# A decoder layer on one core: cross scores and maxima as four 32-column tiles, and a new order of all work

**Profile.** The page is one execution under the profiler, slowest core; times in us unless marked ns, Lnnn a source line. Parts: engine busy times, 40 slices in busy tenths (PEclk is TensorE's granted clock), DMA queues, the critical chain, the costliest instruction groups (busy, mean ns, idle before and its releaser), DMA issues.

```text
span 1299.3 us, 18802 instructions
## 1 busy us (share of the span) xinstructions
PE 1107.9 (85%) x6838; PEld 403.5 (31%) x6838; DVE 869.6 (67%) x2026; ACT 711.0 (55%) x784; POOL 160.3 (12%) x261
## 2 busy tenths in 40 slices
PE   6528888899999999999999999999999998312980
PEld 4313332322322223433343333433343313211550
DVE  5955747377778878887877877777877712584330
ACT  0004667578677776676766777677766784100110
POOL 2202422111111001000000000100001000004123
PEclk9868899899999999999999999999999998555996
DMA  5581313501010000122213000110011000762981
GB/s 180 104 128 42 86 53 57 147 13 54 13 46 29 14 14 14 45 63 82 78 50 115 13 26 27 49 26 26 14 46 42 13 2 13 260 168 63 321 266 17
DMA packets 85101, 91.60 MB, mean 71 GB/s; under 512 B 20513, under 2 KB 77537, under 8 KB 85009
## 3 DMA queue, kind: packets, MB, share of 16 engines
q1 hardware_dynamic: 78504, 81.35, 22.5%
q10 hardware_dynamic: 4584, 6.88, 1.7%
q0 software_dynamic: 1920, 2.16, 1.1%
HBM read 74.73 MB, written 15.63 MB: 70 GB/s over the span
## 4 chain that ended last, share of the span: by engine, by line
PE 73%; DMA 7%; DVE 6%; issue 3%; ACT 3%; POOL 1%; ACTq 0%; DVEq 0%; POOLq 0%; SPq 0%
PE po L1418 25%; PE scores L1398 20%; PE g L1505 16%; PE g L1491 3%; ACT probs L969 3%; DMA out<-self_region,idx_scatter 2%; DMA out<-wo_sb,idx_scatter 1%; PE g L1481 1%; PE g L1464 1%; PE g L1497 1%; PE g L1569 1%; DMA out<-wxq_sb,idx_scatter 1%; PE g L1455 1%; DVE mx L1202 1%; DMA self_region<-line_d 1%
## 5 line engine op out<-in xcount | busy, mean ns | idle before, releaser
L969 ACT ACTIVATE probs<-scores 128x1024 f32<-128x1024 f32 (+2 forms) x736 | 681.2, 968 | 355.7 <-PE scores L1398 352.3
L1202 DVE TENSOR_REDUCE mx<-g 128x1 f32<-128x400 f32 (+1 forms) x1024 | 522.3, 568 | 130.8 <-PE g L1505 128.8
L1505 PE MATMUL g<-cross_region,even_region 96*128 96x400 bf16 (+1 forms) x1024 | 282.1, 339 | 4.7 <-issue 4.6
L1398 PE MATMUL scores<-even_region,cross_region 99*128 99x512 bf16 (+1 forms) x832 | 246.1, 380 | 1.6 <-ACT probs L969 1.0
L1418 PE MATMUL po<-probs,cross_region 128*32 128x512 f32 (+1 forms) x1664 | 221.7, 604 | 0.4 <-ACT probs L969 0.4
L1505 PEld LDWEIGHTS g<-cross_region,even_region 96*128 96x128 bf16 x1024 | 85.9, 97 | 257.4 <-DVE mx L1202 180.1
L1418 PE MATMUL po<-probs,self_region 128*32 128x512 f32 (+3 forms) x1280 | 154.7, 557 | 5.5 <-POOL probs L918 4.9
L1398 PE MATMUL scores<-self_region 36*128 36x512 bf16 (+3 forms) x640 | 111.0, 361 | 20.1 <-ACT probs L969 10.2
L1398 PEld LDWEIGHTS scores<-even_region,cross_region 99*128 99x128 bf16 (+1 forms) x832 | 72.0, 99 | 125.0 <-ACT probs L969 68.1
L886 POOL TENSOR_TENSOR rstd<-mv,half 128x1 f32<-128x1 f32 x48 | 27.1, 564 | 608.7 <-DVE mv L1043 608.3
L918 POOL TENSOR_SCALAR_AFFINE_SELECT probs<-probs 128x256 f32<-128x256 f32 x128 | 59.1, 468 | 233.0 <-ACT probs L969 232.2
(11 more groups left out here) (202 smaller groups left out, 839.3 us busy)
## 6 DMA issues: line engine op xcount, KB each, us to landing
cross_region<-in_w SPq DMA_DIRECT2D x16, 1024.0 KB, 12.4
even_region<-xq_d SPq DMA_DIRECT2D x192, 64.0 KB, 2.3
self_region<-in_w ACTq DMA_DIRECT2D x6, 1024.0 KB, 6.6
self_region<-in_w SPq DMA_DIRECT2D x6, 1024.0 KB, 12.7
cross_region<-xk_d SPq DMA_DIRECT2D x24, 200.1 KB, 10.7
xb<-in_x SPq DMA_DIRECT2D x32, 128.0 KB, 3.0
xb<-x_d SPq DMA_DIRECT2D x32, 128.0 KB, 2.2
probs<-in_w SPq DMA_DIRECT2D x4, 1024.0 KB, 12.3
```

Source lines behind the costliest of these rows:

```text
L969: act.activation(probs[0:rows, s % 4, :, off:], ps[s % 2][0:rows, :, off:], ACT.Exp, scale=LSCALE if QUADS[n][0] == "self" else 1.0).then_ ...
L1202: dve.reduce_max(mx[:, k % 2, b, h, c:c + 1], g[:, 0:n_keys], AX_X).then_inc(g_free, 1)
L1398: mm = pe.matmul(ps[s % 2][0:rows, a, off:], lhs, rhs, start=True, stop=True)
L1505: mm = pe.matmul(g[:, 0:n_keys], q_max[k % 2][0:NS * DH, h, b * P:(b + 1) * P], k_cross[0:NS * DH, 4 * (k % 4) + h, start:start + n_keys], ...
```

**Old kernel.**

| | before |
|---|---|
| median of three runs | 1300.19 us |
| the profiled execution, its own time | 1301.11 us |
| its span, first to last instruction | 1299.3 us |
| mean granted TensorE clock | 0.928 |
| TensorE busy (matmul) | 1107.9 us, 85% |
| VectorE busy | 869.6 us, 67% |
| ScalarE busy | 711.0 us, 55% |
| matmul records | 6838 |
| maxima (line 1505), matmul, 1024 records | 282.1 us busy |
| cross scores (line 1398), 832 records | 246.1 us busy |
| cross value products (line 1418), 1664 records | 221.7 us busy |
| first self scores / first maximum / first cross scores | 100.82 / 248.14 / 503.20 us |
| last maximum / last value product | 1040.89 / 1088.59 us |

**Reference program.**

```
x = x + self_attention(layernorm(x))
x = x + cross_attention(layernorm(x), ctx)
x = x + mixture_of_experts(layernorm(x))
```

**Change tried.** It does two things.

1. The matmul of a cross score (128 keys by 512 queries for one head) is issued as four matmuls with a stationary operand of 32 keys each, into the four quarters of the same PSUM buffer; the last block, of 65 keys, as three of 32, 32 and 1. The matmul of a maximum (128 queries by 400 keys) is issued as four of 32 queries. The moving operand is the same for all four. The numbers that are computed are the same, and so are all other instructions of these steps.
2. The planner's account of time is changed, and with it the order of all work. `place()` adds 0.11 us whenever a step on TensorE has another shape than the one before, and the steps' own costs are lowered in turn. DMA becomes an entry of its own: a step that starts a transfer takes SP's issue time, and the transfer then takes its time on "DMA" one after the other. The table `W` has new numbers, with own weights for context, line and `x` steps as long as the lines of the second query tile are not loaded.

```diff
-W = dict(hungry=0.8769, fed=0.006, act_near=0.5998, max=1.197, max_ahead=0.0252, max_from=74.04,
...
+W = dict(start=0.252, hungry=2.38, fed=0.0138, act_near=0.2601, max=2.2344, max_ahead=0.05, max_from=72.59,
...
-    free = dict.fromkeys(("PE", "DVE", "ACT", "POOL", "SP"), 0.0)
-    LAG, LAND = 0.15, 2.3
+    free = dict.fromkeys(("PE", "DVE", "ACT", "POOL", "SP", "DMA"), 0.0)
+    free["shape"] = ""
+    LAG, LAND, SWITCH = 0.15, 2.3, 0.11
...
-            out = [("PE", 0.14 + 0.86 * self_share(n), before, ("pv", n), LAG)]
+            out = [("PE", 0.01 + 0.86 * self_share(n), before, ("pv", n), LAG)]
...
-            return [("ACT" if j == 0 and side else "SP", 5.3, before, ("lines_in", j, side), 6.0)]
+            return [("ACT" if j == 0 and side else "SP", 5.3, before, ("lines_asked", j, side), 0.0),
+                    ("DMA", 4.0, [("lines_asked", j, side)], ("lines_in", j, side), LAND)]
...
-            return [("SP", 2.8, before, ("keys", step[1]), 9.0)]
+            return [("SP", 2.8, before, ("keys_asked", step[1]), 0.0),
+                    ("DMA", 10.0, [("keys_asked", step[1])], ("keys", step[1]), LAND)]
...
         here, then, new = dict(free), [], {}
+        shape = "columns" if step[0] in ("pv", "max") else "whole"
+        if step[0] == "scores":
+            shape = "rows" if quads[step[1]][0] == "self" else "columns"
         for engine, us, before, event, lag in work(step):
...
             start = max(ready, here[engine])
+            if engine == "PE":
+                us += SWITCH * (here["shape"] != shape)
+                here["shape"] = shape
...
+        early = ("lines_in", 1, 1) not in at
+        if early and name in ("ctx", "lines", "x"):
+            return W["early_" + name]
...
                     else:
-                        lhs = k_cross[0:NS * DH + 3, h, i * P:i * P + rows]
                         rhs = q_scores[g % 2][0:NS * DH + 3, h % 4, :]
+                        for c in range(0, rows, 32):
+                            n_keys = min(32, rows - c)
+                            mm = pe.matmul(ps[s % 2][c:c + n_keys, a, :],
+                                           k_cross[0:NS * DH + 3, h, i * P + c:i * P + c + n_keys], rhs,
+                                           start=True, stop=True)
+                        continue
...
-                    mm = pe.matmul(g[:, 0:n_keys], q_max[k % 2][0:NS * DH, h, b * P:(b + 1) * P],
-                                   k_cross[0:NS * DH, 4 * (k % 4) + h, start:start + n_keys], start=True, stop=True)
+                    for q in range(0, P, 32):
+                        mm = pe.matmul(g[q:q + 32, 0:n_keys], q_max[k % 2][0:NS * DH, h, b * P + q:b * P + q + 32],
+                                       k_cross[0:NS * DH, 4 * (k % 4) + h, start:start + n_keys],
+                                       start=True, stop=True)
```

More of the change, by code:

```diff
@@ L69 @@
 NS = len(Q_SLOTS)
-W = dict(hungry=0.8769, fed=0.006, act_near=0.5998, max=1.197, max_ahead=0.0252, max_from=74.04,
-         max_end=19.49, prep=1.8742, x=0.571, lines=4.5, ctx=1.0613, keys=0.3123, ones=0.0115, query=0.0473,
-         weights=0.014, start=0.05, late=4.4478)
+W = dict(start=0.252, hungry=2.38, fed=0.0138, act_near=0.2601, max=2.2344, max_ahead=0.05, max_from=72.59,
+         max_end=8.352, prep=0.7203, x=0.8092, lines=0.6125, ctx=1.4858, keys=0.045, early_ctx=0.2835,
+         early_lines=9.408, early_x=5.6, ones=0.756, query=0.294, weights=0.003, late=1.5249)
 def build_plan():
@@ L186, in work @@
             w = self_share(n)
-            out = [("PE", 0.06 + (0.28 if k == "self" else 0.39) * w, start + [("exp", s - 2)], ("scores", s), LAG),
+            out = [("PE", 0.05 + (0.22 if k == "self" else 0.39) * w, start + [("exp", s - 2)], ("scores", s), LAG),
                    ("ACT", 0.17 + 0.86 * w, [("scores", s), ("pv", (s - 4) // 2)], ("exp", s), LAG)]
@@ L230, in work @@
             out = [("DVE", 0.45, before, ("norm", u), LAG)]
-            return out + [("SP", 0.6, [("norm", u)], ("xn_stored", u), LAND)] if what == "cross" else out
+            return out + [("SP", 0.6, [("norm", u)], ("xn_asked", u), 0.0),
+                          ("DMA", 0.5, [("xn_asked", u)], ("xn_stored", u), LAND)] if what == "cross" else out
         if kind == "x_turn":
             u = step[3]
-            return [("PE", 0.35, [("norm", u)] + bank, ("x_turn_pe", u), LAG),
+            return [("PE", 0.24, [("norm", u)] + bank, ("x_turn_pe", u), LAG),
                     ("DVE", 0.46, [("x_turn_pe", u)], ("x_turn", u), LAG)]
@@ L298, in work @@
                 out += [("DVE", 0.85, [], ("var", u), LAG), ("POOL", 0.55, [("var", u)], ("rstd", u), LAG)]
-            return out + [("SP", 0.6, [("join", u)], ("stored", u), LAND)]
+            return out + [("SP", 0.6, [("join", u)], ("x_out", u), 0.0), ("DMA", 0.5, [("x_out", u)], ("stored", u), LAND)]
         if kind == "gate":
-            return [("PE", 0.4, [("x_turn", loads_of["cross", step[1]])] + bank, ("gate_pe", step[1]), LAG),
+            return [("PE", 0.36, [("x_turn", loads_of["cross", step[1]])] + bank, ("gate_pe", step[1]), LAG),
                     ("DVE", 0.15, [("gate_pe", step[1])], step, LAG)]
@@ L313, in work @@
             before = [("qm", k)] + [("keys", k)] * (k < 4) if (b, h, c) == (0, 0, 0) else []
-            return [("PE", 0.18, before + bank, ("max_pe", *step[1:]), LAG),
+            return [("PE", 0.175, before + bank, ("max_pe", *step[1:]), LAG),
                     ("DVE", 0.5, [("max_pe", *step[1:])], step, LAG)]
```

25 lines of the change are left out of this document (14 added, 11 removed).

**After the run.** The kernel now needs 4.7% less time.

The changed kernel takes **1241.12 us** (median of four runs, 1235.94 to 1244.24); the kernel before took 1301.04 us beside it (1299.46 to 1303.36). The ratio is 0.9534, with a 95% interval of 0.9497 to 0.9571. The forecast was 1242 us. The profiled execution took 1242.35 us, with a span of 1240.6.

What follows compares the result with a forecast made beforehand. TensorE was taken to bound the kernel between first and last maximum. Terms -17.3 - 30.8 - 3 + 4 - 11 = -58 gave 1243, as median 1242 us; own range 1224 to 1256, 8 in 10 1222 to 1280.

Steps and rivals of the forecast that it cites:

- What bounds: First to last maximum: TensorE sets the time, busy over 97% of about 745 us after the change; VectorE 84%.
- The price of a change of shape, 0.11 us: On TensorE, leaving the 32-column shape costs 0.12 us and entering another 0.10; 0.11 taken, by shape, not data type.
- 157, 280 and 44 changes removed: 17.3, 30.8 and 3 us: Shape changes saved in the self stage, the cross stage with maxima and the stretch behind the last maximum, with gains.
- Four tiles cost 0 per group: Each maximum or cross score as four tiles takes no longer than one whole matmul, over 1856 groups; upper bound 0.02 us.
- Rival (a): At each maximum and cross score, four tiles cost 0.108 us more a group, loads unhidden: 1442 us; chance 0.06.
- Four us back in waits for VectorE: With TensorE shorter, 4 us of the gain is lost to weight loads of maxima waiting for VectorE; bounds 0 and 25.
- The start, 11 us: Context work moves behind first line work, so first self scores come near 90 us instead of 100.82; bounds -25, +5.
- The tail, unchanged: Behind the last value product no code changes, so its 210.71 us stay as they are.
- The sum: Whole kernel: all terms together -58 us, so 1243 us profiled and 1242 us as median.
- (b): Gain turns into waits: banks come free late and stop the three-bank ring of maxima; 1267, up to 1285; chance 0.16.
- (c): The start gives nothing, or key loads delay the first maximum as much: 1253, up to 1262; chance 0.12.
- (d): On TensorE, entering fp32 work costs the 0.11 us, not the shape, so only the start gains: 1290; chance 0.02.

Runs made afterwards that it cites:

- run 2: The change's order of steps with maxima and cross scores as whole 128-column matmuls, as in the kernel before: 1286.12 us, ratio 0.9848 to the kernel before.
- runs 5 and 6: The kernel before, in its own order, with only maxima as four 32-column tiles (1317.3 us), and with only cross scores as such tiles (1352.24 us).
- run 1: The kernel before, in its own order, with maxima and cross scores both cut into 32-column tiles: 1263.51 us, ratio 0.9676 to the kernel before.
- run 9's second table: The change with a second new planner table W, giving another order for the same tiles: 1220.77 us, ratio 0.9354 to the kernel before.

**Why the prediction was right, step by step.**

**What bounds.** TensorE is busy 737.1 of 743.3 us between the first and the last maximum, 99%; the prediction had over 97% of about 745. VectorE is busy 628.2 of these, 84.5%, where 84% were worked out.

**The price of a change of shape, 0.11 us.** Shown. At equal steps run 2 and the change give 0.109 in the cross stage. By single seams it is 0.11 to 0.12 behind a value product, 0.10 to 0.11 behind scores and maxima, and 0.09 to 0.10 ahead of a tile shape; the self stage has 0.12 by run 2. That it belongs to the shape and not to fp32 is shown by runs 5 and 6, where bf16 work pays it to bf16 work.

**157, 280 and 44 changes removed: 17.3, 30.8 and 3 us.** The stages lost 21.7, 27.7 and 9.7, but with other steps in them. From the self stage 7 score steps (0.23 each), 4 value products (0.86), 6 maxima (0.17), one transpose step and two output projections (about 2 together) moved out, 8 us; what is left is some 13.7. Into the cross stage came 8 score steps (0.43), 6 maxima and 4 value products, 8 us; like for like it lost 36. The last stretch lost 2.1 at equal steps (36.26 against 38.33 in run 2, both cut at the value product before the last), the rest is steps moved ahead. Together that is 51 to 52 us against 51 predicted, but some 5 of the 36 are waits that the new order removes (below), so the shape itself gave about 47. At equal steps, from run 2 to the change, it is 10.8, 32.0 and 2.1, 45 us for some 418 changes.

**Four tiles cost 0 per group.** Shown: 0.172 us from one maximum's group to the next, 0.215 for a score's, as whole ones before. Rival (a) needed 0.031 us more a group. The rule of the Trainium skill that it leaned on, "TensorE: Matmul & The Clock Gate", Part 3 (a load overlaps running matmuls only where the row group differs), would have put four loads of 0.095 us into every group; the trace disagrees with it in these four-tile streams, whose loads all share their rows: a whole group takes 0.172 us, less than two such loads.

**Four us back in waits for VectorE.** The step that had the wrong sign. The prediction took the waits of the earlier trace rows as a property of the stage; what TensorE loses by them depends on the order. In the cross stage of before, a score step between two maxima takes 0.484 us on mean behind a run of three maxima (107 of them) and 0.434 to 0.435 behind one or two. The new order has one such place behind a run of three, and there the steps behind one or two take 0.433 to 0.435, in run 2 with whole matmuls as in the change. These 5 us are what the cross stage gained beyond 30.8, and the order gave them. With the tiles in the old order (run 1) some 4 to 9 us do come out. The idle time ahead of the loads of maxima doesn't show this: it is 137.0 us in run 2, 126.7 in run 1, and falls to 41.9 with tiles and order together.

**The start, 11 us.** Mis-sized. The line store came 4.8 us sooner, where 5 were taken, its transfer took 2.3 us in place of 11.0, where 5 were taken, and it is off the chain; the first scores came at 92.68 where 90 were forecast. But the end gains only about 6, by two runs. What the prediction left out is that three projections now stand ahead of the first scores on TensorE, the first of them mostly at the lower clock, and that work moved ahead of the first maximum partly fills time in which TensorE was idle anyway, so that its length there says little. "The same work is left for the stage up to the first maximum" did not hold: more work was put there. The clock took a part as well: in that stage it was 0.89 in the change and 0.93 in before, and TensorE was busy for 31 us at the lower level in place of 16. At half speed the 15 us more are some 7 us, an estimate from these two profiles. How much of that is the order's is open, for run 1 had 0.89 there with the old order, and run 9's second table has 0.93.

**The tail, unchanged.** 213.77 us against 210.71, in code that no step touches. Cut at the value product before the last, the tail took 212.1 us in before, 215.5 in the change, and between 212.0 and 218.6 over all profiled runs, whatever their order, so a single profile's tail is good to a few microseconds.

**The sum.** -58 predicted, -58.7 in the span. The shape term was right to some 4 us by itself; start, waits and tail were each off by 3 to 9 us and cancelled. The parts as measured (-47, -5, -6 and +3) come to -55; the 4 us left over are within what single profiles differ by. So the price and the places of the gain were understood, and that the forecast came within 1 us is luck. Its own range of 1224 to 1256 is added up wrong at the upper end: a start worth nothing and 12 us of waits give 1242 + 11 + 8 = 1261. Of the rivals, (b) is true of the old order, (c) in part (the start gives about half of what was forecast), (a) and (d) are refuted.

**What to carry to other kernels.**

Before making a matmul finer or coarser, list the shapes (rows by columns of the array) that follow each other on TensorE and count the changes: each costs 0.10 to 0.12 us here, so one operation brought to its neighbours' shape gains, and the same operation cut between neighbours of another shape loses, as runs 5 and 6 did with half a change each. Check the odd last block, for a single-column tile behind a 64-column one made the block take longer than it took whole. And where banks are few, an order that sets their users apart is part of the gain that a faster engine promises.

**What the runs showed that was not expected.**

- A matmul of one column behind one of 64 columns pays two changes of shape and a whole stream of its own: 0.63 us a head for the 65 keys (two streams of 0.215 and two changes of 0.10), where one whole matmul takes 0.22.
- Rows count in the shape: 36 rows by 32 columns beside 96 rows by 32 columns pays the same 0.10 us as a whole matmul does, and its exit 0.02 more than from a 128-column self score (0.34 against 0.32).
- A transpose of fp32 passes once (128 columns in 0.109 us); the same as a product with the identity passes twice.
- Nearly twice the instructions of TensorE, 12342 in place of 6838, cost nothing that can be seen: the instruction queue's packets went from 55 to 98, and TensorE is idle for 2.3 us in all of the cross stage with maxima.
